# Attention with q and k tiles padded from 67 rows to 128 rows

## The edit

`qs` and `ks` get 128 rows. Rows 64 to 127 are set to zero at the start, and rows 64 to 66 of `ks` then to -1. Scores and row-max products read all 128 rows. Since a row-max product would now meet the maxima of two batches ago in rows 64 to 66 of `qs`, GpSimd clears these for batches 2 and 3, and TensorE waits for that ahead of the first row-max product of the batch.

```diff
-        qs = s.sb("qs", [MROW + PARTS, 2, T], BF16)
-        ks = s.sb("ks", [MROW + PARTS, 2, T], BF16)
+        qs = s.sb("qs", [P, 2, T], BF16)
+        ks = s.sb("ks", [P, 2, T], BF16)
...
+        cleared, m_cleared = (s.sem(n) for n in ("cleared", "m_cleared"))
...
                         if m >= 2 and t == 0:
                             pool.wait_ge(sc_mm, (m - 1) * NI)
+                            pool.wait_ge(split, n_split)
+                            pool.memset(qs[mrows, m % 2, :], 0.0).then_inc(m_cleared, 1)
+                            pool.wait_ge(m_cleared, m - 1)
...
                         i, k = units[u]
+                        if m >= 2 and u == 0:
+                            pe.wait_ge(m_cleared, m - 1)
...
-                        mm = pe.matmul(pu[:, u % 2, 0:wid], qs[0:64, m % 2, i * P:(i + 1) * P],
-                                       ks[0:64, m % 2, k * BANK:k * BANK + wid], start=True, stop=not diag,
+                        mm = pe.matmul(pu[:, u % 2, 0:wid], qs[:, m % 2, i * P:(i + 1) * P],
+                                       ks[:, m % 2, k * BANK:k * BANK + wid], start=True, stop=not diag,
                                        skip_group_check=True)
...
+                v.memset(ks[MROW:], 0.0).then_inc(cleared, 1)
+                v.wait_ge(cleared, 1)
                 v.memset(ks[mrows], -1.0).then_inc(ready, 1)
-                v.memset(qs[mrows], 0.0).then_inc(ready, 1)
+                v.memset(qs[MROW:], 0.0).then_inc(ready, 1)
```

## The program it belongs to

```python
q = f @ Wq + bq
k = f @ Wk + bk
v = f @ Wv + bv
scale = jnp.float32(np.sqrt(C // 8))
dot = jnp.einsum('bnd,bmd->bnm', q, k) / scale
mask = jnp.tril(jnp.ones((N, N), jnp.float32), -1)
dot = dot - (1.0 - mask) * 10000000000.0
dot = dot - jnp.max(dot, axis=-1, keepdims=True)
e = jnp.exp(dot) * mask
probs = e / (jnp.sum(e, axis=-1, keepdims=True) + 1e-10)
atten = jnp.einsum('bnm,bmd->bnd', probs, v)
```

## Where the time went without the edit

| | before |
|---|---|
| median of 3 runs | 5468.51 us (5461.81 to 5474.26) |
| profiled execution, its own time | 5464.52 us |
| its span | 5462.7 us |
| mean granted TensorE clock | 0.832 |
| TensorE busy | 4855.4 us (89%) |
| VectorE busy | 2831.3 us (52%) |
| ScalarE busy | 2344.8 us (43%) |
| GpSimd busy | 1050.2 us (19%) |

### One profiled run, no edit

How to read it: one execution, slowest core, us unless ns; L and a number is a source line. 1 busy time by engine, 2 the same in 40 slices (tenths; PEclk the granted TensorE clock), 3 DMA queues, 4 the chain that set the end, 5 groups by cost and what they waited for, 6 DMA issues and landing times. The chain is left out here.

```text
span 5462.7 us, 111445 instructions
## 1 busy us (share of the span) xinstructions
PE 4855.4 (89%) x41980; PEld 3210.7 (59%) x41980; DVE 2831.3 (52%) x4165; ACT 2344.8 (43%) x5018; POOL 1050.2 (19%) x900
## 2 busy tenths in 40 slices
PE   7999889999998569999999999750799999999979
PEld 6777622121211257777777777420488787787865
DVE  2111164444441318888888888542365555555534
ACT  1111013333334516777777777440254454444520
POOL 2110012010100015555555555100000000000000
PEclk9999955555557759999999999765798898988979
DMA  1000000010100310000000000377533333333368
GB/s 48 29 29 15 34 34 36 16 46 16 31 23 26 148 62 22 25 25 23 23 23 23 23 23 21 139 253 121 185 94 81 77 87 80 89 77 77 87 131 231
DMA packets 340428, 359.85 MB, mean 66 GB/s; under 512 B 160048, under 2 KB 287152, under 8 KB 326128
## 3 DMA queue, kind: packets, MB, share of 16 engines
q1 hardware_dynamic: 280592, 232.56, 15.6%
q0 software_dynamic: 12480, 55.32, 4.1%
q10 hardware_dynamic: 47040, 67.12, 3.3%
HBM read 214.84 MB, written 139.98 MB: 65 GB/s over the span
## 5 line engine op out<-in xcount | busy, mean ns | idle before, releaser
L2146 DVE COPY cv_gm<-cv_pf 128x512 f32<-128x512 f32 x1024 | 664.4, 686 | 418.1 <-PE cv_pf L2066 417.2
L2182 ACT ACTIVATE cv_gm<-cv_pf 128x512 f32<-128x512 f32 x1024 | 562.5, 597 | 505.6 <-PE cv_pf L2066 504.9
L2066 PE MATMUL cv_pf<-cv_ph,st_mt 64*128 64x128 f32 x8192 | 618.9, 295 | 41.2 <-issue 41.1
L2066 PEld LDWEIGHTS cv_pf<-cv_ph,st_mt 64*128 64x128 f32 x8192 | 546.0, 204 | 157.6 <-issue 90.5
L2087 PE MATMUL cv_py<-cv_gm,cv_ux 128*32 128x128 f32 x16384 | 611.2, 292 | 14.3 <-issue 12.7
L786 DVE TENSOR_REDUCE att_mp<-att_pu 128x1 f32<-128x512 f32 (+2 forms) x576 | 361.2, 643 | 431.9 <-PE att_pu L682 319.9
L708 ACT ACTIVATE att_e<-att_sc 128x512 f32<-128x512 f32 (+1 forms) x576 | 313.0, 560 | 609.6 <-PE att_sc L597 407.1
L1452 DVE SCALAR_TENSOR_TENSOR mm_acc<-mm_raw,mm_cw,mm_acc 128x512 f32<-128x512 f32 x576 | 488.4, 883 | 97.5 <-ACT mm_acc L1353 92.6
L2087 PEld LDWEIGHTS cv_py<-cv_gm,cv_ux 128*32 128x32 f32 x16384 | 452.7, 116 | 65.9 <-issue 22.6
L2027 POOL DMA_DIRECT2D y_prod<-cv_yp x64 | 56.7, 887 | 1457.8 <-DVE cv_yp L2154 1457.8
L682 PE MATMUL att_pu<-att_ks,att_qs 64*128 64x512 bf16 (+2 forms) x576 | 311.5, 560 | 28.1 <-DVE att_mp L786 25.4
(11 more groups left out here) (261 smaller groups left out, 8314.6 us busy)
## 6 DMA issues: line engine op xcount, KB each, us to landing
y_prod<-cv_yp POOLq DMA_DIRECT2D x64, 512.0 KB, 4.1
cv_yr<-y_prod SPq DMA_DIRECT2D x256, 128.0 KB, 3.2
ln_x<-t SPq DMA_DIRECT2D x16, 1024.0 KB, 4.8
hn<-ln_y ACTq DMA_DIRECT2D x16, 1024.0 KB, 4.9
mm_xin<-hn SPq DMA_DIRECT2D x64, 256.0 KB, 3.1
u<-dft_uo SPq DMA_DIRECT2D x16, 1024.0 KB, 4.7
cv_u<-u SPq DMA_DIRECT2D x128, 128.0 KB, 2.9
z_hat<-cv_zo SPq DMA_DIRECT2D x64, 256.0 KB, 3.5
```

The costliest lines, as they stand in the source:

```text
L2066: mm = pe.matmul(pf[:, n % 2, r, x * P:(x + 1) * P], mt[rows, par, half, 4 * n + x, :], ph[rows, k, par * P:(par + 1) * P], start=True, st ...
L2146: copy(gm[:, unit % 2, :, e0:e0 + 4], pf[:, n % 2, side].rearrange("p (x n) -> p n x", x=4)).then_inc(ready, 1)
L2182: evicting(act, lambda dst, src: act.activation(dst, src, ACT.Copy), 0)
```

## Measured

Change in run time: -5.8%.

| | before | after |
|---|---|---|
| median | 5471.39 us (4 runs, 5461.81 to 5476.15) | 5149.62 us (4 runs, 5137.72 to 5165.79) |
| ratio of the times | | 0.9416, 95% interval 0.9386 to 0.9446 |
| span of the profiled execution | 5462.7 us | 5135.1 us |
| mean granted TensorE clock | 0.832 | 0.899 |
| TensorE busy | 4855.4 us | 4459.1 us |

The account below looks back on a forecast made before the run. TensorE was taken to set the pace in attention, at a clock of 0.53 to 0.55 although hardly ever idle. Sum: 5468 - 303 (three batches) - 36 (last part) + 12 (clears) = 5141 us; predicted 5140, range 5050 to 5300.

Parts of the forecast that it names:

- the cause and the direction: Attention: granted clock follows how much of the array is in use, not busy time; 128 rows bring it near full; faster 0.86.
- the prediction's rival: Attention: rows of zeros do not count as use, clock stays at 0.5, only the clears remain, about 5480 us.
- The term of one batch: Overlapping scores and row maxima in attention: 165 us instead of 266 a batch; three batches give back 303 us.
- projections, v and gathers: Part of one batch in attention besides its 144 items: about 25 us, added to 140 us.
- some such loss: Attention: part of the gain may be lost if 32-column and 16-row products pull the clock down at times; no size given.
- The last part: End of attention, scores without row-max products: 64 items in 88 us become some 52, which gives 36 us.
- its own 0.71 us each: Attention items without row-max products: 60/84 = 0.71 us each, from the stretch at 1700 to 1760 us.
- The clears: Attention: added clear of ks, 6.88 us, ahead of the first projection, plus two GpSimd clears, some us each: about 12 us.

## Review

### Why the prediction was right

The prediction was 5140 us (5050 to 5300); measured were 5149.62. It had the cause and the direction right. That it came within 10 us is partly luck: terms were off in opposite ways.

**The main cause.** While two batches overlap, TensorE sets the pace. Before, it was busy 98% of the time and still ran at a granted clock of 0.54, near its lower level of 1.2 GHz, while two of its three main kinds of product used only 64 and 67 of the array's 128 rows. With 128 rows the clock is 0.94 on average, and the same matmuls keep TensorE busy for 150 instead of 260 us a batch. With only the rows of the two products put back, and everything else of the change left in, the kernel took 5477.58 us against 5472.66 before (ratio 1.0018, interval 0.9982 to 1.0055), at a clock of 0.55. In between it is graded:

| rows read by scores / row maxima | clock in the overlapping part | one batch, us | kernel, us |
|---|---|---|---|
| 67 / 64 (before) | 0.54 | 267.8 | 5471.39 |
| 96 / 64 | 0.62 | 246.2 | 5376.39 |
| 128 / 64 | 0.79 | 206.5 | 5268.5 |
| 67 / 128 | 0.86 | 187.3 | 5203.82 |
| 96 / 96 | 0.87 | 185.3 | 5183.67 |
| 128 / 128 (after) | 0.94 | 173.9 | 5149.62 |
| 67 / 64, each preceded by its 128-row twin | 0.95 | 230.5 | 5415.92 |

(Before and after are medians of four runs, the others single runs; the kernels of the second and of the last line ran on another chip, where the kernel before took 5497.6 us.) In the last line each product was made twice, first on 128 rows and then on few. Its granted clock is near full although all few-row products are there, and with 1152 products added the kernel took 5415.92 us, less than the 5477.58 without them. That the added rows hold zeros doesn't matter: the prediction's rival, that zeros don't count as use and the time ends near 5480 us, fell.

**The products are not quicker by themselves.** Between 760 and 800 us only row maxima run, and VectorE's reduction (0.69 us for 512 columns) sets the pace. There the clock is 0.50 in both kernels, so one product can be compared at one clock. Groups of that stretch, by shape, of the kernel before:

```profile
L682 PE MATMUL att_pu<-att_ks,att_qs 64*128 64x512 bf16 x53 | 31.3, 606 | 5.2 <-DVE att_mp L786 3.9
```

and of the kernel after:

```profile
L688 PE MATMUL att_pu<-att_ks,att_qs 128*128 128x512 bf16 x53 | 31.2, 608 | 6.1 <-DVE att_mp L794 5.0
```

606 ns on 64 rows, 608 on 128. At the full clock it is the same: in the kernel that made each product twice, between 1200 and 1300 us, 512 columns took 382 to 388 ns on 128 rows and 381 to 387 on 64 and 67. All that the change brings comes through the clock.

It also shows the limit of the remedy: here the products have 128 rows and the clock stays low. That TensorE waits for VectorE between them is not the whole reason. In the kernel with the twins TensorE was 97% busy from 810 to 850 us, in the same row maxima with every other product on 128 rows, and the clock was 0.50 there too.

The Trainium skill ("TensorE: Matmul & The Clock Gate", Part 1, What's actually happening) describes the clock by how busy TensorE has been of late: "the default state is throttled, and activity releases the throttle." By busy time alone the kernel before would have been at full clock, with 775.8 of the 794 us from 815 on busy. The trace disagrees, with 0.54 there: in this case the rows that the products read count too. The same page (Part 2, Step-by-step) says that the number of rows doesn't matter for the time of a weight load; the trace agrees: between 760 and 800 us, at a clock of 0.50 in both kernels, the load for a row-max product takes 102 ns on 64 rows and 104 on 128.

**The term of one batch was mis-sized.** The prediction had 140 us for 144 items, at 0.95 to 1.0 us each, plus 25 us for projections, v and gathers: 165 us. Measured were 173.9, so three batches gave back 281.8 us and not 303. The exponentials, one for each item, show which part was off (windows of that line alone in the kernel after: ScalarE's busy time and count, clock, DMA share, GB/s):

```profile
1103.00:1143.00 40.00, 24.37 (x44) 1.00 0.00 1
983.00:1063.00 80.00, 24.26 (x48) 0.94 0.24 85
```

In the late part of a batch an item takes 40/44 = 0.91 us, a little better than predicted. In the early part it takes 80/48 = 1.67 us, since the projections, the v products, the gathers and the output products sit between the scores. 144 items at 0.91 us are 131 us, so all the rest costs 43 us and not 25. In these 43 us is more than that work: in the first 80 us of the three batches the clock was 0.88, 0.94 and 0.89 (the prediction had allowed for some such loss), and TensorE sat idle for 11 to 14 of the 80 us. How much each of these costs was not separated, nor what lowered the clock there. (While row maxima are made, the schedule puts eight of their products beside seven items, 8/7 for each item and not 7/8; the 0.91 us include them.)

**The last part** (scores alone) was sized about right: 36 us predicted, 31.5 measured. The prediction put its first 64 items at 52 us, though at its own 0.71 us each they come to 46; 63 of them took 57 us (1328 to 1385 us).

**The clears were sized too high**, 12 us. The timeline of the stage's start in the kernel after (start, length, instruction):

```profile
658.39 3.47 DVE L738 MEMSET att_ks<- 64x4096 uint32 x1 [3.45 <-PEq L252]
...
663.62 6.88 DVE L740 MEMSET att_ks<- 3x8192 bf16 x1 [1.76 <-issue]
...
671.31 3.47 DVE L741 MEMSET att_qs<- 64x4096 uint32 x1 [0.80 <-issue]
...
675.27 2.05 PE L667 MATMUL att_pq<-att_f,att_wqk 128*128 128x512 f32 x2 [9.94 <-DVE att_mp L742]
```

The added clear takes 3.47 us, not the 6.88 of the one with -1: it is written as 4096 words of 4 bytes in each row instead of 8192 numbers of 2 bytes, and both take 0.84 to 0.85 ns for each. The first projection starts at 675.27 instead of 670.75 us, 4.5 us later. The two GpSimd clears hardly held anything up:

```profile
L568 POOL MEMSET att_qs<- x2: 3504/3504/3505, 987.3 to 1159.6; 3x4096 bf16 x2
```

They take 3.50 us each, and in the whole stage TensorE's row-max and score products waited for GpSimd 2.6 us, against 3.3 before. And the first transpose came 1.5 us earlier than before, so the 4.5 us were regained within the first batch's row maxima. With the rows put back and the clears left in, it came 3.3 us later (810.0 against 806.7 us). So the clears cost about 3 to 4 us, and 128 rows in the row maxima gave some 5 us back there.

**The sum.** Forecast was a gain of 327 us; the medians differ by 322, the spans of the two profiled executions by 327.6. In these the batches gave 21 us less than forecast and the last part 4.5 less; the start of the stage came out 1.5 us earlier instead of 12 later, which is 13.5 more; and the layers after attention took 12.8 us less, which is not shown to be due to the change. That these nearly cancel is luck.

**What stays open.** How the rows add up is not settled. 128 rows in the scores and 64 in the row maxima use 61 more rows in every pair than before, as 96 and 96 do, and they give 0.79 and 0.87. Which place in the order of the instructions or which shapes make this difference wasn't tried. Nor is it settled what else counts beside the rows. The prediction read the kernel before as having its clock up once the 64-row products are gone. They ended at 1608 us, and the next 88 us still had 0.54. Windows of the kernel before:

```profile
1612.00:1700.00 88.00, 85.24 (x263) 15.58 (x263) 19.05 (x25) 31.89 (x64) 10.11 (x8) 0.54 0.22 69
1700.00:1760.00 60.00, 49.11 (x263) 10.19 (x256) 2.08 (x3) 43.53 (x85) 0.00 (x0) 0.98 0.01 5
```

In the second window the 67-row scores go on, TensorE is less busy than in the first, and the clock is 0.98. Gone are the products that make the outputs, on 16 rows or with 32 columns. So few rows don't always mean the low clock, and, as the row maxima with their 128-row twins show (97% busy, clock 0.50), more rows don't always lift it.

### What to carry to other kernels

When TensorE is busy nearly all the time and its granted clock is still near 0.5, look at how many rows of the array the products use, before looking for gaps. Rows of zeros cost no time in a matmul here (608 against 606 ns) and raised the clock for the whole mix, so padding a 64-row contraction paid where TensorE set the pace. Measure it: in the first batch's row maxima, where VectorE set the pace, it brought only about 5 us (first transpose at 805.2 us, and at 810.0 with the rows put back), and from 760 us on the clock was 0.50 as before. Useful work in those rows may be better than zeros, if there is any; that was not tried.

### What the runs showed of the hardware

- TensorE was 98% busy for 794 us at a granted clock of 0.54: busy time alone doesn't lift the clock. The convolution with 128x128 tiles has 0.99 at 93% busy (560 to 660 us).
- The effect is on the mix, not on the single product, and zeros count: with 1152 128-row products added, whose rows from 67 on are zeros, a batch went from 266.3 to 230.5 us and the clock from 0.55 to 0.95.
- In row maxima alone the same twins did not lift it: 0.50 with TensorE 97% busy (810 to 850 us).
- 29 rows more in one of the two products (67 to 96) lift the clock from 0.55 to 0.62.
- The clock went from one of its levels to the other within 15 us, and a mean in between is a mix of both: the kernel before has 0.50 from 1345 to 1350 us and 1.00 from 1355 to 1360.
- A VectorE clear of 3 rows by 8192 bf16 took 6.88 us, and one of 64 rows with the same bytes in each, as 4-byte words, 3.47 us: 0.84 and 0.85 ns for each number or word.
